# The mask term of the attention scores on GpSimd instead of VectorE

### What does this kernel compute?

```python
# x: (8, 1024, 128), adj: (8, 1024, 1024), H = 4 heads, dh = 32
h = (x @ W_proj.T).reshape(B, N, H, dh)
scores = s_left[:, :, None, :] + s_right[:, None, :, :] + adjacency[..., None] * we
scores = leaky_relu(scores, 0.2)
pad = (adjacency <= 1e-05)
scores = scores + (NEG * pad)[..., None]        # masked entries drop out of the softmax
attn = softmax(scores, axis=2)
agg = einsum('bijh,bjhd->bihd', attn, h)
out = leaky_relu(x + agg + bias, 0.5)
```

### Which lines change?

The mask instruction leaves VectorE's `prepare` and becomes `masked` in GpSimd's program. GpSimd makes the mask of an element's tile 0 at that tile's first head, and the mask of tile t+1 at the second head of tile t. It waits for the tile's load and for the fold of the tile before, which reads the only `padv` buffer. VectorE's fold still waits for `pad_made`.

```diff
+            def masked(b, t):
+
+                e = escore[:, t % 2, :]
+                pool.wait_ge(S[f"e_loaded{t % 2}"], b * (8 * T) + 16 * (t // 2 + 1))
+                if b or t:
+                    made(pool, "e_made", b, t)
+                pool.sem_inc(S["apart"], 1)
+                pool.tensor_scalar(padv[:, :], e, 1e-5, MASKED, ALU.is_le, ALU.mult)\
+                    .then_inc(S["pad_made"], 1)
+
+            def scores(b, pb, t, g, j):
+                if t == 0 and g == 0 and j == 0:
+                    masked(b, 0)
+                if g == 0 and j == 1 and t + 1 < T:
+                    masked(b, t + 1)
+
-            run(pool, norm0=inv_std(0), norm1=inv_std(1), norm2=inv_std(2), finish=finish)
+            run(pool, scores=scores, norm0=inv_std(0), norm1=inv_std(1), norm2=inv_std(2), finish=finish)
...
             def prepare(b, t):
 
                 e = escore[:, t % 2, :]
-                dve.wait_ge(S[f"e_loaded{t % 2}"], b * (8 * T) + 16 * (t // 2 + 1))
-                if t:
-                    made(dve, "e_made", b, t)
-                dve.tensor_scalar(padv[:, :], e, 1e-5, MASKED, ALU.is_le, mul)\
-                    .then_inc(S["pad_made"], 1)
                 made(dve, "pad_made", b, t + 1)
                 dve.scalar_tensor_tensor(e, e, rowc[:, R_AW + 2 * DH:NR], padv[:, :], mul, add)\
                     .then_inc(S["e_made"], 1)
```

### What does the profiler show before the change?

How to read it: one execution, slowest core, us unless ns; L and a number is a source line. 1 busy time by engine, 2 the same in 40 slices (tenths; PEclk the granted TensorE clock), 3 DMA queues, 4 the chain that set the end, 5 groups by cost and what they waited for, 6 DMA issues and landing times. The chain is left out here.

```text
span 2150.4 us, 40616 instructions
## 1 busy us (share of the span) xinstructions
PE 1627.0 (76%) x16627; PEld 1188.3 (55%) x16627; DVE 1335.9 (62%) x2895; ACT 1282.1 (60%) x1817; POOL 144.3 (7%) x168
## 2 busy tenths in 40 slices
PE   3575678797788868787788878778787977878655
PEld 2432565386545765466554774457653765447545
DVE  2244557667676666656676667666586676766633
ACT  2223677646783477826786377836776367836950
POOL 0000000001000100001000010001000010002001
PEclk8688689998999989998999989998899989999778
DMA  3100200103000120002001020002001030000100
GB/s 99 49 1 20 80 30 21 40 2 109 21 29 23 52 68 21 32 9 99 21 21 40 11 99 30 21 21 89 31 21 40 2 109 21 30 1 21 50 1 11
DMA packets 32416, 80.25 MB, mean 37 GB/s; under 512 B 4938, under 2 KB 14696, under 8 KB 32104
## 3 DMA queue, kind: packets, MB, share of 16 engines
q1 hardware_dynamic: 31080, 73.45, 9.9%
q0 software_dynamic: 1152, 4.19, 0.6%
HBM read 73.44 MB, written 4.19 MB: 36 GB/s over the span
## 5 line engine op out<-in xcount | busy, mean ns | idle before, releaser
L797 PE MATMUL QB<-ident,work 128*128 128x128 f32 x2048 | 312.7, 307 | 72.9 <-ACT work L1007 68.8
L1007 ACT ACTIVATE work<-work,ebias 128x1024 f32<-128x1024 f32 x256 | 293.6, 1147 | 76.4 <-DVE ebias L1328 75.5
L797 PEld LDWEIGHTS QB<-ident,work 128*128 128x128 f32 x2048 | 274.9, 161 | 111.4 <-ACT work L1007 83.9
L1310 DVE CUSTOM_DVE_ANT_0 work<-escore,sr 128x1024 f32<-128x1024 f32 x256 | 307.8, 1221 | 29.2 <-issue 13.0
L999 ACT ACTIVATE work<-work,sl 128x1024 f32<-128x1024 f32 x256 | 285.7, 1144 | 26.6 <-DVE zmax L1310 26.6
L871 ACT ACTIVATE work<-QB 128x1024 f32<-128x1024 f32 x256 | 259.7, 1015 | 7.4 <-DVE x L1413 4.5
L580 PE MATMUL R<-work,t_hi 128*128 128x128 f16 x2048 | 179.1, 222 | 5.3 <-DVE work L1096 5.1
L580 PE MATMUL R<-work,t_lo 128*128 128x128 f16 x1024 | 177.2, 222 | 0.0
L580 PEld LDWEIGHTS R<-work,t_hi 128*128 128x128 f16 x2048 | 161.6, 100 | 9.4 <-issue 3.7
L644 PE MATMUL QA<-ident,side 128*128 128x128 f32 x512 | 101.9, 364 | 85.3 <-DMA side<-in_adj 47.7
L1096 DVE TENSOR_TENSOR side<-side 128x512 f16<-128x512 f32 (+1 forms) x144 | 107.8, 749 | 91.3 <-ACT side L871 90.8
(11 more groups left out here) (207 smaller groups left out, 3609.4 us busy)
## 6 DMA issues: line engine op xcount, KB each, us to landing
side<-in_adj SPq DMA_DIRECT2D x64, 512.0 KB, 3.4
escore<-in_adj SPq DMA_DIRECT2D x64, 512.0 KB, 3.2
x<-in_x SPq DMA_DIRECT2D x8, 512.0 KB, 4.7
out<-x POOLq DMA_DIRECT2D x8, 512.0 KB, 4.6
work<-in_L_gnn_conv_w SPq DMA_DIRECT2D x1, 1088.0 KB
work<-in_L_gnn_w_ih SPq DMA_DIRECT2D x1, 384.0 KB
work<-in_L_gnn_w_hh SPq DMA_DIRECT2D x1, 192.0 KB
escore<-in_L_gnn_w_se SPq DMA_DIRECT2D x9, 1.5 KB
```

What stands on the lines that cost most here:

```text
L797: last = pe.transpose(q[:, col(j)], zbuf[:, h, col(j)], ident[:, :])
L1007: act.activation(zbuf[:, h, :], zbuf[:, h, :], ACT.Exp, bias=ebias[:, t, h:h + 1], scale=1.0, accum_out=rsum[:, t, h:h + 1])\
L1310: dve.tensor_tensor_reduce(out=zbuf[:, h, :], in0=e, in1=sr[:, h, :], scale=1.0, scalar=-3e38, op0=add, op1=mx, accum_out=zmax[:, t, h:h + ...
```

### How long did it take before?

| | before |
|---|---|
| median of three runs | 2149.53 us |
| the profiled execution: its own time, its span | 2152.23 us, 2150.4 us |
| TensorE matmul busy | 1627.0 us (76%) |
| VectorE busy | 1335.9 us (62%), 2895 instructions |
| ScalarE busy | 1282.1 us (60%) |
| GpSimd busy | 144.3 us (7%), 168 instructions |
| idle time of ScalarE ahead of the exponentials (line 1007) | 76.4 us, of it 75.5 us until VectorE's `ebias` |

### What was expected?

No engine is full; VectorE, ScalarE and TensorE hand over small pieces and the late one sets the pace. From 2149.5 us, 22 us won less 7 us given back makes 2134.5 us, range 2112 to 2168.

### What happened to the run time?

Run time went up by 1.3%.

The changed kernel takes 2176.24 us (median of four runs, 2175.86 to 2184.03) against 2150.33 us for the kernel before (median of four runs, one more than ahead of the prediction); the ratio is 1.0128, with a 95% interval of 1.0104 to 1.0153. It is slower by 26 us where 15 us less were forecast. The profiled execution took 2184.03 us, the slowest of the four, so its sums stand some 8 us above the median.

What follows compares the result with a forecast made beforehand.

Steps and rivals of the forecast that it cites:

- The price of GpSimd beside VectorE: GpSimd reads SBUF beside VectorE: 7 us given back, citing scores of 1.303 us at most against 1.220 us median.
- its bounds of 1 to 7 us: Estimated length of one 128x1024 mask on GpSimd, from its 1040-column fill (0.95 us) and eight times its 128-column operation (0.91 us).
- The fold should rarely wait: At VectorE's fold: GpSimd's mask can start early and is needed only four score passes later, each 1.22 us.
- Half of the freed 44 us: 64 masks of 0.69 us leave VectorE; about half, 22 us, shortens the kernel, as some runs end in idle VectorE.
- ScalarE's wait of 1.97 us: In the next tile's preparation, ScalarE stood idle 1.97 us, taken as showing VectorE's mask and fold on the path.
- The prediction's own way to a slower kernel, 2169 us: Long GpSimd masks hold up VectorE's two-input operations: 1.0 us lost for 0.7 us won per tile; slower had chance 0.31.

### Why was the prediction wrong?

It forecast 2134.5 us, 15 us faster, in a range up to 2168 us; the kernel takes 2176.24 us, 1.3% slower. Its sum was 22 us won on VectorE less 7 us for GpSimd reading SBUF beside it, with nothing for late masks and nothing for what a held VectorE does to TensorE.

**The main cause** is one mask in eight. The mask of each element's tile 0 starts on GpSimd at the moment in which VectorE starts to scale the second normalisation's rows, since both wait for the same GpSimd result. The eight scalings then take 3.78 us instead of 2.14 us. TensorE, which waits for all eight, stands idle for 3.5 to 4.7 us instead of 1.5 to 3.1 us, and its granted clock over the 12 us from the start of the scaling is 0.72 at all seven places, instead of 1.00 at two and 0.86 at five; these are the seven places between two elements. With this mask moved 14 us later on the same engine, and nothing else changed, the kernel took 2149.07 us (ratio to the kernel before 0.9987, with the mask beside the scaling 1.0128); with this operation added to the kernel before, its result not needed, the time rose by 0.88%, 18 us.

**The price of GpSimd beside VectorE was mis-sized.** The prediction took 7 us for it, with no working that gives 7 us, from the scores' spread of 1.22 to 1.30 us in a kernel in which GpSimd made no mask, as if spread thin. It is 18 to 30 us (0.88% added alone, 1.4% when moved away), at one place. How long a mask would take was not the error: 3.63 us lie inside its bounds of 1 to 7 us. Scores are held in places too: 18 of 256 last longer than the longest before, seven of them the first score of tile 0, which starts just after GpSimd's mask of tile 1 and takes 2.08 us instead of 1.23 us. That this costs time is not shown: from tile 0 to tile 2 the first seven elements need 331.0 us with these held scores, and 332.5 us in the kernel before with tile 0's mask added on GpSimd, where no score is held.

**"The fold should rarely wait" was right in number and wrong in price.** The fold is VectorE's step that takes up a finished mask, and 56 of 64 folds do not wait. Seven wait 3.81 us each and pay nothing in their own stretch: with those masks back on VectorE the time from tile 4 to tile 5 stays at 160.5 us for seven elements. The last waits 14.3 us, because in GpSimd's program the mask stands behind the scaling and the store of the element before, and costs about 13 us: with that one mask back on VectorE the kernel took 2167.94 us, a ratio of 1.0066 instead of 1.0128. The prediction asked when the mask's inputs are ready, and not what GpSimd has to finish first.

**Half of the freed 44 us was too much.** With 63 masks left out altogether, and nothing on GpSimd, the kernel took 2140.8 us against 2153.56 us: 13 us, not 22 us. The prediction rested on ScalarE's wait of 1.97 us behind one mask and fold. It was read rightly, this wait did shrink, to 1.25 us; but from tile 2 to tile 4 the kernel without masks needs 310.2 us for seven elements and the kernel before 310.8 us. A wait that shrinks at one step had another one behind it.

**The prediction's own way to a slower kernel, 2169 us, had the right side and the wrong place.** It put 1 us of loss on every tile, for 0.7 us won. With the mask of tile 0 moved 14 us later and the one late mask of the last element back on VectorE, and 63 masks still on GpSimd, the kernel took 2147.47 us against 2157.21 us, faster than the kernel before.

The sum: 0.88% for the mask of tile 0 and 0.62% for the late mask, less 0.59% for the freed time, make 0.9% of the measured 1.28%; with the 1.4% that moving tile 0's mask away brought, they make 1.4%. Each of these terms is known to 0.2 or 0.3%, so the runs do not settle the rest. With both places mended the kernel came to 0.9961, where the single gains together promised 0.993; that gap, too, is about as large as the intervals leave open.

### What carries over to other kernels?

When work moves to an idle engine, look at what VectorE does in the very microseconds in which it will run: two operations that wait for the same signal start together every time, and here, on a serial stretch, the loss was passed on to TensorE, which stood idle longer and then ran at a lower granted clock. Read the receiving engine's program in order, above all for the last element, where nothing covers a wait behind a store. And price freed time by leaving the work out, not by its busy time.

### What was not expected of the hardware?

A mask of 3.63 us on GpSimd does not hold VectorE for its whole length. Of the eight scalings beside it two last 1.16 us, one near the mask's start and one at its end, and the others their usual 0.34 us. A score that starts with the mask takes 0.85 us longer (2.08 us instead of 1.23 us), and the next runs at full speed beside the same mask:

```profile
477.56 3.63 POOL L578 TENSOR_SCALAR padv<-escore 128x1024 f32<-128x1024 f32 x1 [21.76 <-issue]
...
477.60 2.08 DVE L1321 CUSTOM_DVE_ANT_0 work<-escore,sr 128x1024 f32<-128x1024 f32 x1 [0.21 <-DVE escore L1306]
479.61 1.21 DVE L1321 CUSTOM_DVE_ANT_0 work<-escore,sr 128x1024 f32<-128x1024 f32 x1
```

The trace has more of this. All 17 scores that start in the first 0.8 us of a mask end 2.11 or 2.12 us into it, whenever they started; all 27 that start later in a mask take their usual 1.21 to 1.23 us, the four that run past its end too. So the scores are held near the mask's start alone, the scaling at both ends. The other way round, the three masks that start while a score is running take 3.96 to 4.31 us.

The Trainium skill (SBUF — State Buffer, Who interferes with whom) says that of a VectorE operation in a two-port mode or with two SBUF inputs and a GpSimd operation that reads SBUF, the one that starts first has the shared ports for the whole instruction and the other fully blocks. The trace agrees that a mask holds a score, which has two SBUF inputs, and not on the length: the holds are of about 0.8 us inside a mask of 3.63 us.
